# Crossed keys and values of the fp8 attention: all eight groups made in the stages in front of it and kept in device memory

## The edit

- The products of the context with all crossed key and value weights become 32 products of 128 by 512 (two fp32 matmuls each) in the layer 1 stages, the start of the layer 2 attention and its first group, mostly in place of `pe_stay_awake`. ScalarE takes each from PSUM into one of three slots, and each pair (512 KB) is stored to device memory.
- VectorE takes the statistics of the keys there; the factors of all groups are made once, in the first group.
- A group loads its keys and values from device memory. The fills KX0, KX1, VX0, VX1, the statistics and factors of KX0 and KX1, and the takes of VX0 and VX1 leave the group. The apply of the key factors and the four times four transposes stay.
- The order inside a group is new on all engines, and the self part alternates between two banks for scores and two for turned probabilities.
- A few semaphores are merged, and the loads of the layer 2 feed-forward weights and the Hadamard matrix come at another point.

```diff
+KVX_BLOCKS = 32
+KVX_SLOT = [0, 1, 2, 0, 1, 2, 0, 1, 2, 0, 1, 0, 1, 0, 1, 0]
+KVX_BANK = [0, 1, 0, 1, 2, 3, 4, 0, 1, 0, 1, 3, 4] + [n % 2 for n in range(KVX_BLOCKS - 13)]
...
+def load_kx_weights(e, m, d):
+    w = d.l2_wkvx.rearrange("(c p) (b n) -> b p c n", p=P, n=512)
+    for b, dst in enumerate((m.kn, m.ksq)):
+        e.dma_start(dst[:, :, :].rearrange("p k n -> p (k n)").rearrange("p (c n) -> p c n", c=DC), w[b]).then_inc(m.l2_wx, 16)
+def plan_kvx(m, d):
+    w = d.l2_wkvx.rearrange("(c p) (b n) -> b p c n", p=P, n=512)
+    slots = (m.kT[:, :], m.v[:, :, :].rearrange("p k n -> p (k n)"), m.qT[:, :, :].rearrange("p h n -> p (h n)"))
+    puts = (m.kx_put0, m.kx_put1, m.kx_put2)
+    weights = [m.kn[:, :, :].rearrange("p k n -> p (k n)"), m.ksq[:, :, :].rearrange("p k n -> p (k n)"),
+               m.wf[:, 0:1024], m.wf[:, 1024:2048]]
+    weights = [v.rearrange("p (c n) -> p c n", c=DC) for v in weights]
+    groups = m.kvx_scratch.rearrange("j k p (g n) -> j g p k n", n=HD)
+    def stored(k):
+        return 16 * KVX_SLOT[:k].count(KVX_SLOT[k])
+    def load_value_weights(e):
+        e.wait_ge(m.l2_wx, 32)
+        for b in (2, 3):
+            e.dma_start(weights[b], w[b]).then_inc(m.l2_wx, 16)
+    def product(e, n, cs=range(DC)):
+        k = n // 2
+        for c in cs:
+            if c == 0 and n >= 2:
+                e.wait_ge(m.kx_out, n - 1)
+            last = e.matmul(m.ps[:, KVX_BANK[n], :], m.ctxT[:, c, k % NC * P:(k % NC + 1) * P],
+                            weights[k // NC * 2 + n % 2][:, c, :], start=(c == 0), stop=(c == DC - 1))
+        if c == DC - 1:
+            last.then_inc(m.kx_fill, 1)
+    def take(e, n):
+        k = n // 2
+        e.wait_ge(m.kx_fill, n + 1)
+        if n % 2 == 0 and stored(k):
+            e.wait_ge(puts[KVX_SLOT[k]], stored(k))
+            held = max(i for i in range(k) if KVX_SLOT[i] == KVX_SLOT[k])
+            if held < NC:
+                e.wait_ge(m.kx_stats, held + 1)
+        e.activation(slots[KVX_SLOT[k]][:, n % 2 * 512:n % 2 * 512 + 512], m.ps[:, KVX_BANK[n], :], ACT.Copy)\
+            .then_inc(m.kx_out, 1)
+    def stats(e, ch, k):
+        e.wait_ge(m.kx_out, 2 * k + 2)
+        for g in range(L2_GROUPS):
+            last = e.bn_stats(m.khst[:, k, g, :], slots[KVX_SLOT[k]][:, g * HD:(g + 1) * HD])
+        last.then_inc(m.kx_stats, 1)
+    def store(e, k):
+        e.wait_ge(m.kx_out, 2 * k + 2)
+        e.dma_start(m.kvx_scratch[k // NC, k % NC], slots[KVX_SLOT[k]]).then_inc(puts[KVX_SLOT[k]], 16)
+    def wait_stored(e, k, slots=range(3)):
+        for s in slots:
+            e.wait_ge(puts[s], 16 * KVX_SLOT[:k].count(s))
+    def load_keys(e, g):
+        e.dma_start(m.kxr[:, :, :], groups[0][g]).then_inc(m.l2_wx, 16)
+    def load_values(e, g):
+        e.dma_start(m.v[:, :, :], groups[1][g]).then_inc(m.l2_vx, 16)
+    return Named(load_value_weights=load_value_weights, product=product, take=take, stats=stats, store=store, wait_stored=wait_stored,
+                 load_keys=load_keys, load_values=load_values)
...
-            weights.load_kvx(e, 0)
+            kvx.load_value_weights(e)
+            for k in range(3):
+                kvx.store(e, k)
         @block.tensor
         def _(e):
-            pe_stay_awake(e, m, 20)
+            pe_stay_awake(e, m, 3)
+            e.wait_ge(m.l2_wx, 32)
+            kvx.product(e, 0)
+            kvx.product(e, 1)
             pe_turn(e, m, n_norm, m.xn, lambda t: (m.norm_out, NT * n_norm + t + 1))
-            pe_stay_awake(e, m, 4)
-            pe_open_y(e, m)
+            kvx.product(e, 2)
             e.wait_ge(m.turned_out, DC * (turn_of(n_norm) + 1))
             for t in range(NT):
                 for c in range(DC):
                     last = e.matmul(m.ps[:, 2 + t, :], m.xnT[:, c, t * P:(t + 1) * P],
                                     m.ctxT[:, c, t // 2 * SC:(t // 2 + 1) * SC], start=(c == 0), stop=(c == DC - 1))
                 last.then_inc(m.l1_s, 1)
-            pe_stay_awake(e, m, 18, 6)
+            kvx.product(e, 3)
+            e.wait_ge(m.kx_out, 4)
+            pe_open_y(e, m)
             for t in range(NT):
                 e.wait_ge(m.l1_p, t + 1)
                 if t >= 2:
@@ -994,31 +1093,41 @@
                     last = e.transpose(m.ps[:, 6 + t % 2, k * P:(k + 1) * P],
                                        m.prob[:, t // 2, t % 2, k * P:(k + 1) * P], m.ident[:, :])
                 last.then_inc(m.l1_pT, 1)
+                kvx.product(e, 4 + t // 2, (t % 2,))
                 e.wait_ge(m.l1_pT_out, t + 1)
                 for k in range(4):
                     e.matmul(y_tile(m, t), m.probT[:, t // 2, (t % 2) * 512 + k * P:(t % 2) * 512 + (k + 1) * P],
                              m.ctx[:, 4 * (t // 2) + k, :], start=False, stop=False, skip_group_check=True)
             pe_close_y(e, m)
+            kvx.product(e, 6)
...
+            kvx.stats(e, ch, 0)
+            e.wait_ge(m.l2_par, 80)
...
+            for k in (1, 2):
+                kvx.stats(e, ch, k)
             dve_add_y(e, m, 2)
...
@@ -1058,13 +1169,15 @@
                 e.dma_start(dst, src.rearrange("(c p) n -> p c n", p=P)).then_inc(m.l1_w, 16)
             for dst, src in ((m.w3[:, 0], d.l3_wq), (m.w3[:, 1], d.l3_wp)):
                 e.dma_start(dst, src.rearrange("(c p) n -> p c n", p=P)).then_inc(m.l3_w, 16)
+            for k in range(3, 6):
+                kvx.store(e, k)
         @block.tensor
         def _(e):
-            pe_stay_awake(e, m, 20)
+            for n in range(7, 10):
+                kvx.product(e, n)
             pe_turn(e, m, n_norm, m.xn, lambda t: (m.norm_out, NT * n_norm + t + 1))
-            pe_stay_awake(e, m, 4)
-            pe_open_y(e, m)
+            kvx.product(e, 10)
             e.wait_ge(m.turned_out, DC * (turn_of(n_norm) + 1))
             e.wait_ge(m.l1_w, 64)
             for o in range(DC):
@@ -1077,32 +1190,42 @@
                 for c in range(DC):
                     last = e.matmul(m.ps[:, 5 + t // 2, (t % 2) * D:(t % 2 + 1) * D], m.xnT[:, c, t * P:(t + 1) * P],
                                     m.w256[:, 2, c, :], start=(c == 0), stop=(c == DC - 1))
+            e.wait_ge(m.kx_out, 11)
+            pe_open_y(e, m)
             e.wait_ge(m.l1_relu, DC)
             for t in range(NT):
                 for c in range(DC):
                     e.matmul(y_tile(m, t), m.h2T[:, c, t * P:(t + 1) * P], m.w256[:, 1, c, :],
                              start=False, stop=False, skip_group_check=True)
             pe_close_y(e, m)
+            kvx.product(e, 11)
+            kvx.product(e, 12)
...
+            for k in range(6, NC):
+                kvx.store(e, k)
+            kvx.wait_stored(e, NC)
+            kvx.load_keys(e, 0)
+            for k in range(NC, 2 * NC):
+                kvx.store(e, k)
+            kvx.wait_stored(e, 2 * NC)
+            kvx.load_values(e, 0)
+            for i, (src, c) in enumerate(((d.l2f_gate, DC), (d.l2f_up, DC), (d.l2f_down, L2_I // P))):
+                e.dma_start(m.wf3[:, i, :].rearrange("p (c n) -> p c n", c=c),
+                            src.rearrange("(c p) n -> p c n", p=P)).then_inc(m.l2f_w, 16)
+            e.dma_start(m.had[:, :], d.hadamard).then_inc(m.l2f_w, 16)
             with e.Fori(0, G - 1) as g:
+                n0 = U0 + UNITS * g
                 e.wait_ge(m.l2_qs, g + 1)
                 weights.load_q(e, g + 1)
-                e.wait_ge(m.l2_fill, FILLS * g + QX1 + 1)
+                e.wait_ge(m.l2_fill, FILLS * g + V0 + 1)
                 weights.load_kv(e, g + 1)
+                e.wait_ge(m.l2_qxs, g + 1)
+                weights.load_qx(e, g + 1)
+                e.wait_ge(m.l2_normed, len(NORMED) * g + len(NORMED))
+                kvx.load_keys(e, g + 1)
                 e.wait_ge(m.l2_wos0, g + 1)
                 weights.load_out(e, g + 1, 0)
-                e.wait_ge(m.l2_qxs, g + 1)
-                weights.load_qx(e, g + 1)
-                e.wait_ge(m.l2_fill, FILLS * g + VX1 + 1)
-                weights.load_kvx(e, g + 1)
                 e.wait_ge(m.l2_wos1, g + 1)
                 weights.load_out(e, g + 1, 1)
+                e.wait_ge(m.o, n0 + UNITS)
+                kvx.load_values(e, g + 1)
         @block.tensor
         def _(e):
-            pe_stay_awake(e, m, 31)
+            for n in range(13, 18):
+                kvx.product(e, n)
             pe_turn(e, m, n_norm, m.xn2, lambda t: (m.norm_out, NT * (n_norm + 1) + t + 1))
-            pe_stay_awake(e, m, 32)
-            pe_open_y(e, m)
+            for n in range(18, 22):
+                kvx.product(e, n)
             def fill(g, f, first=False):
...
-                if f in (KX0, KX1, VX0, VX1):
-                    w = m.wkx if f in (KX0, KX1) else m.wvx
-                    k0 = 4 if f in (KX1, VX1) else 0
-                    blocks = [(m.ctxT[:, :, (k0 + i) * P:(k0 + i + 1) * P], w[:, :, :]) for i in range(4)]
-                else:
```

(206 more changed lines are left out.)

360 lines of the change are left out of this document (200 added, 160 removed).

## The program it belongs to

```python
# xn = ln(ln(x)); for the self part q, k, v come from fp8-rounded inputs, G = 8, NH = 16, D = 128
q  = head_ln(fp8_linear(xn, wq,  q_in_scale))      # (b, 256, 16, 128)
qx = head_ln(fp8_linear(xn, wqx, qx_in_scale))     # (b, 256, 16, 128)
k  = head_ln(fp8_linear(xn, wk,  k_in_scale))      # (b, 256, 8, 128)
v  = fp8_linear(xn, wv, v_in_scale)                # (b, 256, 8, 128)
kx, vx = split(ctx @ w_kv_x.T)                     # (b, 512, 8, 128) each, fp32
kx = head_ln(kx)
self_out  = gqa(q,  k,  v)
cross_out = gqa(qx, kx, vx)
y = fp8(concat(self_out, cross_out) / proj_smooth) @ wproj.T
```

## Baseline

| | before |
|---|---|
| time, median (us) | 1054.31 |
| time of the profiled execution (us) | 1053.76 |
| its span (us) | 1052.0 |
| TensorE matmul busy | 972.2 us, 92% |
| VectorE busy | 752.4 us, 72% |
| ScalarE busy | 571.5 us, 54% |
| GpSimd busy | 319.6 us, 30% |

### Profiler output for the unedited kernel

The page is one execution under the profiler, slowest core; times in us unless marked ns, Lnnn a source line. Parts: engine busy times, 40 slices in busy tenths (PEclk is TensorE's granted clock), DMA queues, the critical chain, the costliest instruction groups (busy, mean ns, idle before and its releaser), DMA issues. The chain is left out here.

```text
span 1052.0 us, 19098 instructions
## 1 busy us (share of the span) xinstructions
PE 972.2 (92%) x6347; PEld 781.2 (74%) x6347; DVE 752.4 (72%) x2006; ACT 571.5 (54%) x1311; POOL 319.6 (30%) x353
## 2 busy tenths in 40 slices
PE   8899999989999889999999999999998788999888
PEld 6799998877994546787878787879696466445587
DVE  4777878774436358878787878787877786785453
ACT  2556666552222115767677777767775544387232
POOL 2523232144633003424252525353430000000461
PEclk9999999999999999999999999999999999999999
DMA  6100010002202140101111111011000060330120
GB/s 204 41 31 21 16 37 2 1 1 84 76 8 67 51 160 14 49 31 31 31 30 30 30 30 30 30 30 30 20 1 1 20 110 19 107 80 2 52 69 21
DMA packets 43544, 44.57 MB, mean 42 GB/s; under 512 B 5956, under 2 KB 39492, under 8 KB 43076
## 3 DMA queue, kind: packets, MB, share of 16 engines
q1 hardware_dynamic: 43480, 43.72, 14.7%
HBM read 38.30 MB, written 3.83 MB: 40 GB/s over the span
## 5 line engine op out<-in xcount | busy, mean ns | idle before, releaser
L1755 POOL TENSOR_TENSOR sb_late_hrs<-sb_late_hve,sb_mhalf 128x4 f32<-128x4 f32 x56 | 56.9, 1017 | 184.5 <-DVE sb_late_hve L1635 184.5
L190 DVE TENSOR_SCALAR sb_prob<-sb_prob,sb_rinv 128x512 f32<-128x512 f32 (+1 forms) x192 | 106.0, 594 | 3.4
L1502 ACT ACTIVATE sb_prob<-ps,sb_bias 128x512 f32<-128x512 f32 (+1 forms) x128 | 73.1, 578 | 53.4 <-DVE sb_bias L1642 53.4
L138 PE MATMUL ps<-sb_zeros 128*128 128x512 bf16 x371 | 90.6, 394 | 11.3 <-PEq L1053 3.3
L1470 ACT ACTIVATE sb_late_qxn<-ps,sb_late_hnb,sb_late_hrs 128x128 f32<-128x128 f32 x224 | 84.3, 464 | 22.2 <-POOL sb_late_hnb L1756 22.2
L201 PE MATMUL ps<-sb_ident,sb_prob 128*128 128x128 f32 x640 | 86.5, 274 | 6.6 <-DVE sb_prob L190 6.1
L201 PEld LDWEIGHTS ps<-sb_ident,sb_prob 128*128 128x128 f32 x640 | 74.3, 141 | 13.9 <-DVE sb_prob L190 7.8
L138 PEld LDWEIGHTS ps<-sb_zeros 128*128 128x128 bf16 x371 | 36.1, 100 | 54.9 <-issue 21.2
L1303 PE MATMUL ps<-sb_late_kT,sb_late_qxT 128*128 128x512 f32 x128 | 62.7, 612 | 12.0 <-ACT sb_prob L1502 10.6
L99 POOL TENSOR_TENSOR sb_rstd<-sb_veps,sb_mhalf 128x4 f32<-128x4 f32 x9 | 9.1, 1007 | 211.7 <-DVE sb_veps L90 211.7
L459 ACT ACTIVATE sb_l_probTa<-ps 128x512 fp32r<-128x512 f32 x64 | 34.7, 595 | 60.9 <-PE ps L201 60.9
(11 more groups left out here) (408 smaller groups left out, 2829.8 us busy)
## 6 DMA issues: line engine op xcount, KB each, us to landing
sb_wo<-in_l_wproj SPq DMA_DIRECT2D x16, 256.0 KB, 2.9
sb_l0e_gu<-in_l_gu SPq DMA_DIRECT2D x10, 352.0 KB, 3.7
sb_l_kst<-l_k_scratch SPq DMA_DIRECT2D x8, 400.0 KB
sb_l3e_gu<-in_l_gu SPq DMA_DIRECT2D x9, 256.0 KB, 3.0
sb_wq<-in_l_wq SPq DMA_DIRECT2D x4, 512.0 KB, 3.9
sb_wo<-in_l_wo SPq DMA_DIRECT2D x4, 512.0 KB, 3.9
sb_wq<-in_l_wq SPq DMA_DIRECT2D x8, 256.0 KB, 3.1
sb_wq<-in_l_wqx SPq DMA_DIRECT2D x8, 256.0 KB, 3.2
```

The costliest lines, as they stand in the source:

```text
L138: e.matmul(m.ps[:, bank, :], m.zeros[:, 0:P], m.zeros[:, :], start=True, stop=True)
L190: last = e.tensor_scalar(m.prob[:, u % 2, t, 0:kc * P], m.prob[:, u % 2, t, 0:kc * P], m.rinv[:, u % 2, t:t + 1], None, ALU.mult)
L1502: last = e.activation(m.prob[:, s % 2, t, 0:w], src, ACT.Exp, bias=m.bias[:, s % 2, t:t + 1], scale=SCORE_SCALE, accum_out=m.rsum[:, s % 2 ...
L1755: ch(e.tensor_tensor(m.hrs[:, j, :], m.hve[:, j, :], m.mhalf[:, 0:4], ALU.pow))
```

## On the chip

The edit cost 1.8% of the run time.

The changed kernel takes 1074.06 us (median of four runs, 1072.38 to 1075.69), the kernel before 1054.19 us (median of four); the ratio is 1.0176 (95% interval 1.0146 to 1.0206). The forecast was 1020 us, in a range of 1006 to 1037.

The account below looks back on a forecast made before the run. The prediction took TensorE to bound the kernel where the change acts. From 1054.3 us it took 48.5 us saved in the groups and added 14 us for products, key statistics and power: 1019.8 us, predicted as 1020, range 1006 to 1037.

Parts of the forecast that it names:

- The term for the middle groups: Layer 2 attention: 6.5 us saved in each of the seven groups before the last, leaving 45.5 us a group.
- The loads and stores of device memory should stay hidden, as the DMA engines are 10% busy: Layer 2 attention groups: device memory transfers were to add no time, the DMA engines being 10% busy in a group.
- The first group: First group of layer 2 attention: counted among the seven groups before the last, 6.5 us saved, 45.5 us left.
- The power over 64 columns on GpSimd: First group: the one wide power, its price shown in no row, put at 4 us together with VectorE's key statistics.
- the products in front: Ahead of the groups: 64 new instructions cost 57 us, replace zero products of 41.0 us; 10 us counted as added.
- the last group: Last group of layer 2 attention: limited by other work as well, so only 3 us saved.
- The rival that was named: Layer 2 groups stay at 52 us through the units' dependent chain, about 1070 us; slower by over 0.5% given 0.04.

## Looking back

### Why the prediction was wrong

**The term for the middle groups failed, and with it the sign.** The prediction took 7.8 us of products out of each group of 52 us, gave 1.3 us back for waits and put a middle group at 45.5 us. That number was within reach, but the changed kernel didn't reach it: its middle groups take 51.4 to 53.3 us, with TensorE idle for 7.6 us in one piece in each. The failed term is the wait: the prediction counted the new order as 1.3 us less waiting and gave the orders of GpSimd's program and of the loads no wait at all. The main cause is the order of GpSimd's program. In the kernel before, it made the layer norm factors of QX1, which the running group needs at once, ahead of the split of the next group's query weights (scaling them and writing a rounded part and a remainder). The change put the split first, and the load of those weights behind a wait that ends only when the old group's values are used. GpSimd stood 7.3 us before the weights with the ready statistics behind them, ScalarE waited 7.9 us for the factors, and TensorE 7.6 us for ScalarE. With those two steps of GpSimd exchanged and nothing else, the kernel took 1038.2 us and not 1074.1, a middle group 45.3 to 45.6 us (the sixth one 48.1). The six middle groups of the profiled runs are 36 us of that: 311.8 against 275.7 us.

**"The loads and stores of device memory should stay hidden, as the DMA engines are 10% busy" was the second faulty step.** With GpSimd's order left as the change has it, the loads did not stay hidden. A share of busy time says nothing about when a load is issued. The query weights came late because their issue stood behind another transfer's wait in one queue in program order. Sent directly ahead of the 512 KB of crossed values, but still behind that wait, they were in use 2.95 us after issue instead of 4.2 us, and the kernel took 1062.4 us; sent a group earlier, ahead of the wait, it took 1047.6 us. With GpSimd's two steps exchanged the same late load cost little: GpSimd still waited 3.1 us for it, ScalarE at most 0.2 us for GpSimd's factors. The Trainium skill says in "DMA: Bandwidth & Descriptors", section "Anatomy of one DMA — SWDGE (gpsimd) path", that a wait on a semaphore happens on the sequencer that issues, before dispatch. The section describes transfers issued by GpSimd; here SyncE issues, and the trace agrees: the values are issued at 594.32 us, when the wait in the program ahead of them is over, and the weights behind them at 595.22 us.

**The first group was mis-sized.** It was put at a middle group's 45.5 us, and all that is new in front of it and in it at 14 us. The stretch from layer 1 to the first group grew by 5.4 us, less than the 14; but the first group took 71.4 us. Two waits were in it. The power over 64 columns on GpSimd, whose price was open, took 10.6 us and was put, with the key statistics, at 4 us; TensorE stood 9.1 us in one wait behind it. Then TensorE waited 6.1 us more for the second group's query weights, whose load stood behind all stores of the values and 3 MB of feed-forward weights. In a kernel that already sent the later groups' query weights early, those loads were moved to the front as well: the first group fell from 72.9 to 66.5 us and the time by 7.5 us; with the power cut to 8 columns on top, which leaves out the key factors of the later groups, to 59.6 us and by another 5.7 us. The other 14 us above a middle group weren't taken apart; three of the context products, an estimated 5.3 us at 0.89 us for each of their six matmuls, are a part, and 4.1 us for which TensorE still waited at the key rows.

**Right was that the products in front cost little; the last group was mis-sized to the good side.** That the products mostly fill time in which TensorE was fed zeros held: 5.4 us for some 50 us of products. The last group gave 8.3 us where 3 were forecast. It splits no next weights, so it hasn't the wait of the others; that this is the reason is read from the program, no run tests it. At the start 3.2 us were lost ahead of layer 1, where hardly anything changed; in the six runs of variants the same place lay between 322.8 and 325.7 us, so this is taken as spread.

The sum against the forecast: 38.8 us in six middle groups (311.8 against 273), 17.3 us up to the end of the first group (168.8 against 92.0 + 45.5 + 14), 5.3 us less in the last group, 3.2 us at the start: together 54.0 us, near the 54.3 us from the forecast 1019.8 to the median of 1074.1; the rest of the kernel was 0.5 us shorter.

**The rival that was named had the right result for the wrong reason.** It had groups of 52 us through the chain of the units, and 1070 us. The groups did stay there, but the order of the units allows 45.5 us. That the 1070 us are close to the measured time is luck: they charge 16 us for the products in front, of which 5.4 us were felt, and know neither the 17.2 us that the first group lost nor the 8.3 us that the last one gained.

**What stays open:** sending the loads early, with the split still ahead of the factors, gave middle groups of 47.2 to 47.8 us. Up to 2.2 us of TensorE's wait for the rows was left in each, at a granted clock of 1.00 in four of the six, so the clock isn't the reason; that this wait is the whole distance to 45.5 us isn't shown. Both changes together took 1041.9 us, with middle groups of 46.5 to 47.9 us. The first two of these have a clock of 1.00, so they are longer without its help, beside a VectorE busy for 1.4 to 2.3 us more; in the other four the clock is 0.93 as well, and no run separates the two.

### What to carry to other kernels

Work that leaves the limiting engine is a gain only if each in-order program beside it, the DMA queue's too, still delivers before it is needed: write down for the new order what stands in front of each step on a helping engine, and which wait that has. Put what the running iteration needs ahead of what prepares the next one, and put a prefetch ahead of any wait for this iteration's end. The two remedies don't add up by themselves: the first alone took 1038.2 us, the second alone 1047.6 us, both with the first group's loads early too 1041.9 us. So a gain is to be read anew once the order has changed. An operation made wide to save instructions is to be priced at its width, when nobody else can run in its place.

### What the runs showed of the hardware

**A power on GpSimd grows with its columns.** 128x4 took 1.01 us, 128x8 1.64 us and 128x64 10.60 us, that is about 0.16 us a column; a product over 128x56 took 0.31 us.

**VectorE's scaling slows beside GpSimd.** In one middle group each, the eight 128x256 scalings took 350 ns in the changed kernel, where GpSimd stands still or works at another time, and 786 ns on average with GpSimd's factors first, where the splits run beside five of them. These five took 0.50 to 1.43 us, the other three 0.34 to 0.35 us. VectorE's 128x512 scalings beside the 128x4 power took 0.49 us, as they did alone. The same instructions, from the groups of instructions of the two kernels:

```profile
L190 DVE TENSOR_SCALAR sb_prob<-sb_prob,sb_rinv 128x256 f32<-128x256 f32 x8 | 2.5, 350 | 0.1
```

```profile
L190 DVE TENSOR_SCALAR sb_prob<-sb_prob,sb_rinv 128x256 f32<-128x256 f32 x8 | 6.0, 786 | 0.1
```

The kernel before had the same slow scalings in a group, so they are no new cost of the change:

```profile
L190 DVE TENSOR_SCALAR sb_prob<-sb_prob,sb_rinv 128x256 f32<-128x256 f32 x8 | 5.8, 761 | 0.1
```

The Trainium skill says in "GPSIMD Engine Reference", section "Specifications", that the two engines share SBUF interfaces and get in each other's way in VectorE's two-port modes. The rows above agree in that the scalings are slow beside GpSimd's splits; in which mode they ran no row shows. VectorE was busy for 35.1 us in the changed kernel's group and 38.6 us in the one with the factors first. Some of the removed wait may have come back this way, as 7.6 us of wait gave back 6 us a group; no run isolates it.

**The clock fell in the long wait of each middle group.** The granted clock of the six middle groups is 0.90 to 0.94 in the changed kernel and 1.00 with GpSimd's factors first. In the changed kernel TensorE did nothing from 598.2 to 605.8 us; the windows read:

```profile
599.00:601.00 2.00, 0.00 (x0) 0.00 (x0) 0.12 (x1) 0.00 (x0) 1.47 (x2) 1.00 0.73 209
601.00:603.00 2.00, 0.00 (x0) 0.00 (x0) 0.00 (x0) 0.00 (x0) 1.92 (x3) 0.72 0.00 2
603.00:605.00 2.00, 0.00 (x0) 0.00 (x0) 0.00 (x0) 0.76 (x3) 1.92 (x3) 0.50 0.00 0
605.00:607.00 2.00, 1.21 (x5) 1.21 (x6) 0.00 (x0) 2.00 (x7) 1.84 (x3) 0.50 0.00 0
607.00:609.00 2.00, 2.00 (x8) 1.64 (x8) 0.35 (x1) 1.85 (x6) 1.92 (x3) 0.57 0.00 0
609.00:611.00 2.00, 2.00 (x15) 1.68 (x14) 1.69 (x5) 0.85 (x4) 1.02 (x1) 1.00 0.00 0
```

The clock was at 0.50 (1.2 GHz) when work began again and back at 1.00 (2.4 GHz) near 609 us. TensorE's busy time in a middle group is 43.3 us with the dip and 42.2 us without it, 1.1 us apart. With the early loads and the factors first together it fell behind a shorter wait of 1.9 us, in a stretch in which TensorE still had work for 0.77 of 2 us, and its busy time in that group was 44.4 us.
